# Two counters for the results of expert tiles, and attention work moved to other slots

### Which function is being tuned?

```python
x = x + 0.5 * prototypes(norm(x))      # top 2 of 32 low-rank experts
x = x + sparse_attention(norm(x))      # window, compressed and selected keys
x = x + 0.5 * prototypes(norm(x))
x = x + 0.5 * moe(norm(x))             # top 2 of 8 experts, 128 -> 512 -> 128, relu
x = x + latent_attention(norm(x))      # 8 heads, keys and values from a latent of 32
x = x + 0.5 * moe(norm(x))
```

### Which lines change?

Results have one counter for odd and one for even tiles, so the scatter of tile n waits for that of n-2; targets of padding rows are limited to one of two dummy areas by the tile's parity. The table of tiles is made right after the last positions, with its prefix sum as one product with a triangular constant and a reduction; the weights of the first two tiles are loaded before the rows are all scattered. The first item of the attention is combined on DVE. Attention constants are set once the last yT is there. In the attention the value matmuls stand in the second or third quarter and the sums in the fourth; the latent rows come three slots later and the first division one slot earlier. Some buffers have other places in SBUF.

```diff
-NRES = NPLACE + TS
+NRES = NPLACE + 2 * TS
+NOWHERE = 2 ** 20
...
+C_TRI = C_FOUR + 2 * NCMP
+NCONST = C_TRI + E * E
...
+    c[:, C_TRI:C_TRI + E * E] = np.tri(E).reshape(-1)
...
+        def results_out(n):
+
+            return 16 * T * (n // 2 + 1)
...
-            def load_tile(r, j):
+            def load_weights(r, j):
...
+            def load_rows(r, j):
+                n = r * NT + j
...
+                def all_scattered(k):
+                    sp.wait_ge(scattered[k], 128 * len(range(k, NB, NL)) * (r + 1))
+
+
+                if r == 0:
+                    all_scattered(0)
+                for j in range(2):
+                    load_weights(r, j)
                 for k in range(NL):
-                    done = [b for b in range(NB) if b % NL == k]
-                    sp.wait_ge(scattered[k], 128 * len(done) * (r + 1))
+                    all_scattered(k)
                 for j in range(NT):
-                    load_tile(r, j)
-                sp.wait_ge(y_out, 16 * T * NT * (r + 1))
+                    if j >= 2:
+                        load_weights(r, j)
+                    load_rows(r, j)
+                for n in ((r + 1) * NT - 1, (r + 1) * NT - 2):
+                    sp.wait_ge(y_out[n % 2], results_out(n))
...
-                    if n > 0:
-                        pool.wait_ge(y_out, 16 * T * n)
+                    if n >= 2:
+                        pool.wait_ge(y_out[n % 2], results_out(n - 2))
                     for t in range(T):
                         nc.gpsimd.indirect_dma_start(
                             out=yrow,
                             out_offset=bass.IndirectOffsetOnAxis(ap=goal[:, n % TRING, t:t + 1], axis=0),
-                            in_=yt[:, n % 2, t, :], in_offset=None).then_inc(y_out, 16)
+                            in_=yt[:, n % 2, t, :], in_offset=None).then_inc(y_out[n % 2], 16)
...
-                pool.wait_ge(gathered[b % 2], 32 * (b // 2 + 1))
-                rows_of = gy[:, b % 2]
-                for k in range(2):
-                    for t in range(T):
-                        i = nc.gpsimd.tensor_scalar(rows_of[:, k, t, :], rows_of[:, k, t, :], gk[:, b, k, t:t + 1], None, ALU.mult)
-                i.then_inc(combined, 1)
-                for k in range(2):
-                    pool.wait_ge(combined, 3 * b + 1 + k)
-                    nc.gpsimd.tensor_tensor(x[:, b], x[:, b], rows_of[:, k], ALU.add).then_inc(combined, 1)
+
+                if b > 0:
+                    pool.wait_ge(gathered[b % 2], 32 * (b // 2 + 1))
+                    rows_of = gy[:, b % 2]
+                    for k in range(2):
+                        for t in range(T):
+                            i = nc.gpsimd.tensor_scalar(rows_of[:, k, t, :], rows_of[:, k, t, :], gk[:, b, k, t:t + 1], None,
+                                                        ALU.mult)
+                    i.then_inc(combined, 1)
+                    for k in range(2):
+                        pool.wait_ge(combined, 3 * b + 1 + k)
+                        nc.gpsimd.tensor_tensor(x[:, b], x[:, b], rows_of[:, k], ALU.add).then_inc(combined, 1)
                 yield from idle(25 - 14)
                 pool.wait_ge(norm["m_"].xn_ready, T * (b + 1))
-                nc.gpsimd.tensor_tensor(x[:, b], x[:, b], over_tiles(bOb[:], D), ALU.add).then_inc(bO_ready, 1)
+                nc.gpsimd.tensor_tensor(x[:, b], x[:, b], over_tiles(bOb[:], D), ALU.add).then_inc(bias_ready, 1)
...
-                yield from idle(3)
+                yield from idle(6)
...
-                yield from idle(6 + POST_AT - LEAD + 7)
+                yield from idle(3 + POST_AT - LEAD + 7)
...
-                if t == 3 and values_at(u) is not None:
+
+                if values_at(u) is not None and t == (2 if values_at(u)[1] == 0 else 1):
                     q, k = values_at(u)
                     pe.wait_ge(p_ready, H1 * T * b + (q * T + k + 1) * HQ)
                     if q == 0 and k == 0:
@@ -1082,6 +1111,8 @@
                         pe.wait_ge(oT_ready, NQ * b + q)
                     for i in range(HQ):
                         mm(ps[DC * i:DC * (i + 1), 4, :], ckt[:, a, k, :], PT[:, k % 2, i, :], k == 0, k == T - 1)
+                if t == 3 and values_at(u) is not None:
+                    q, k = values_at(u)
                     for i in range(HQ):
                         m = mm(ps[DC * i:DC * (i + 1), 5, :], ones[:, 0:DC], PT[:, k % 2, i, :], k == 0, k == T - 1)
...
+                if b == NB - 1:
+                    tile_table(r)
...
-                dve.wait_ge(gk_ready, NB * (r + 1))
...
-                nc.vector.tensor_copy(last[:, 0:1], ntile[:, 0:1])
-                link(nc.vector.tensor_scalar(jump[:], ntile[:], float(-TS), float(CAP), ALU.mult, ALU.add))
-                for e in range(1, E):
-                    link(nc.vector.tensor_tensor(last[:, e:e + 1], last[:, e - 1:e], ntile[:, e:e + 1], ALU.add))
-                link(nc.vector.memset(jump[:, E - 1:E], BIG))
+                nc.vector.tensor_scalar(jump[:], ntile[:], float(-TS), float(CAP), ALU.mult, ALU.add)
+                link(nc.vector.tensor_tensor(upto_e[:], ntile[:].unsqueeze(1).to_broadcast([P, E, E]),
+                                             const[:, C_TRI:C_TRI + E * E].rearrange("p (a b) -> p a b", a=E), ALU.mult))
+                nc.vector.memset(jump[:, E - 1:E], BIG)
+                link(nc.vector.tensor_reduce(last[:], upto_e[:], X, ALU.add))
...
-                        dve.wait_ge(y_out, 16 * T * (n - TRING + 1))
-                    nc.vector.tensor_copy(goal[:, n % TRING, :], xt[:, n % TRING, :, D].bitcast(U32))
+                        dve.wait_ge(y_out[n % 2], results_out(n - TRING))
+                    nc.vector.tensor_tensor(goal[:, n % TRING, :], xt[:, n % TRING, :, D].bitcast(U32),
+                                            place[:, 2 * NB + 1 + n % 2, :], ALU.min)
...
-                        dve.wait_ge(y_out, 16 * T * (n - 1))
+                        dve.wait_ge(y_out[n % 2], results_out(n - 2))
...
-                dve.wait_ge(y_out, 16 * T * NT)
+                dve.wait_ge(yT_ready, NT)
...
+                if b == 0:
+                    dve.wait_ge(gathered[0], 32)
+                    combine(0, gy[:, 0]).then_inc(combined, 3)
...
-                yield
+                yield from idle(3)
...
-                yield from idle(5 + 41)
+                yield from idle(3 + 40)
                 divide(b, 0)
-                yield from idle(POST_AT - LEAD - 40)
+                yield from idle(POST_AT - LEAD - 39)
...
-    place.append(NPLACE + np.arange(P)[:, None] * T + np.arange(T)[None])
+    place.append(np.full((P, T), NOWHERE))
+    for odd in range(2):
+        place.append(NPLACE + odd * TS + np.arange(P)[:, None] * T + np.arange(T)[None])
```

More of the change, by code:

```diff
@@ L162 @@
 C_FOUR = C_BASE + E
-NCONST = C_FOUR + 2 * NCMP
+C_TRI = C_FOUR + 2 * NCMP
+NCONST = C_TRI + E * E
 DELTA_W = 2 * TOPK
@@ L276, in build @@
         full = sb("full", [P, E, CAP // TS])
-        jump = sb("jump", [P, E])
+        jump, upto_e = sb("jump", [P, E]), sb("upto_e", [P, E, E])
         after, hop = sb("after", [P, NT, E]), sb("hop", [P, NT, E])
-        place = sb("place", [P, NB * 2 + 1, T], U32)
+        place = sb("place", [P, NB * 2 + 3, T], U32)
         tabf, tab = sb("tabf", [P, 2, NT]), sb("tab", [P, 2 * NT], I32)
@@ L381, in build @@
             wt, bcol = sb("wt", [P, TRING, WCOLS], F32R), sb("bcol", [P, TRING, FC + 1])
-            xt, yt = sb("xt", [P, TRING, T, RW]), sb("yt", [P, 2, T, D])
-            goal = sb("goal", [P, TRING, T], U32)
+            xt = sb("xt", [P, TRING, T, RW])
             xTh, xTl = sb("xTh", [P, 2, S], F32R), sb("xTl", [P, 2, S], F32R)
-            hf, hh, hl = sb("hf", [P, 2, S]), sb("hh", [P, 2, FC, S], F32R), sb("hl", [P, 2, FC, S], F32R)
+            hf = sb("hf", [P, 2, S])
+            yt, goal = sb("yt", [P, 2, T, D]), sb("goal", [P, TRING, T], U32)
             yT = sb("yT", [P, 2, S])
+            hh, hl = sb("hh", [P, 2, FC, S], F32R), sb("hl", [P, 2, FC, S], F32R)
         with ExitStack() as scope:
+            ks, cqs = sb("ks", [KS, 2, H1, S], F32R), sb("cqs", [KS, 2, 3, S], F32R)
+            kT = sb("kT", [P, 2, S])
+            inv0, off, onum = sb("inv0", [P, S]), sb("off", [P, S]), sb("onum", [P, S])
+            gy = sb("gy", [P, 2, 2, T, D])
+            oT = sb("oT", [P, NQ, S])
+            cqT, cqR = sb("cqT", [3 * DC, S]), sb("cqR", [3 * DC, S], F32R)
+            kR = sb("kR", [KS, S], F32R)
+            ckt = sb("ckt", [P, 2, T, DC])
+            nm = sb("nm", [P, 2, NQ, T, HQ])
+            PT = sb("PT", [P, 2, HQ, S])
             mlane, glane = Lane("m_", bank=SIDE), Lane("g_", bank=SIDE)
@@ L391, in build @@
             glane.xn_again = sb("g_xn_again", [P, T, RW])[:]
[L392 to L400, removed]
         with ExitStack() as scope:
@@ L440, in build @@
             sem("pTs_psum"), sem("pTs_ready"))
```

(21 more changed lines are left out.)

### Where does the old version spend its time?

The page is one execution under the profiler, slowest core; times in us unless marked ns, Lnnn a source line. Parts: engine busy times, 40 slices in busy tenths (PEclk is TensorE's granted clock), DMA queues, the critical chain, the costliest instruction groups (busy, mean ns, idle before and its releaser), DMA issues.

```text
span 1654.2 us, 20320 instructions
## 1 busy us (share of the span) xinstructions
PE 1251.0 (76%) x6546; PEld 811.7 (49%) x6546; DVE 976.1 (59%) x3210; ACT 654.6 (40%) x1473; POOL 452.1 (27%) x520
## 2 busy tenths in 40 slices
PE   4778787887888754888827978888888796488880
PEld 2556565665666543666603333333333343366660
DVE  3666867767666443666627566657556563366654
ACT  1232332422323213666603544444445443366660
POOL 1133022010220221444543124132242012144551
PEclk9768897988989766999958989989989897699995
DMA  9843920000000004555310000000000000455535
GB/s 331 294 136 127 370 73 14 1 14 1 14 14 1 14 13 160 200 196 192 131 54 13 13 14 13 21 19 13 1 13 14 1 14 13 157 201 198 192 133 166
DMA packets 79369, 147.07 MB, mean 89 GB/s; under 512 B 15616, under 2 KB 41120, under 8 KB 73248
## 3 DMA queue, kind: packets, MB, share of 16 engines
q1 hardware_dynamic: 69280, 125.25, 22.2%
q0 software_dynamic: 9984, 20.53, 3.6%
HBM read 80.41 MB, written 65.34 MB: 88 GB/s over the span
## 4 chain that ended last, share of the span: by engine, by line
PE 57%; DVE 23%; issue 7%; ACT 5%; DMA 4%; POOL 3%; SPq 1%; POOLq 0%; DVEq 0%; ACTq 0%
PE ps L702 51%; PE ps L705 6%; DVE nm L1851 3%; POOL yrow L663 2%; DMA yrow<-yt,goal 2%; ACT light_arena L1182 1%; DVE light_stats L1392 1%; DVE light_arena L1415 1%; DVE light_arena L1453 1%; POOL xrow L632 1%; DVE ks L1859 1%; ACT light_arena L1145 1%; DVE light_arena L1417 1%; DMA gz<-yrow 1%; DVE oT L1795 1%
## 5 line engine op out<-in xcount | busy, mean ns | idle before, releaser
L1851 DVE TENSOR_REDUCE nm<-ps 128x1 f32<-128x512 f32 x256 | 172.4, 687 | 176.0 <-PE ps L702 175.2
L663 POOL DMA_INDIRECT yrow<-yt,goal x184 | 181.0, 984 | 235.0 <-DMA yrow<-yt,goal 125.0
L1324 ACT ACTIVATE PT<-ps 128x512 f32<-128x512 f32 x256 | 147.8, 595 | 222.1 <-PE ps L702 221.6
L1729 DVE TENSOR_TENSOR hl<-hf,hh 128x512 fp32r<-128x512 f32 x184 | 129.1, 701 | 107.2 <-ACT hh L1241 104.1
L1234 ACT ACTIVATE hf<-ps,bcol 128x512 f32<-128x512 f32 x184 | 126.7, 688 | 119.7 <-PE ps L702 68.7
L702 PE MATMUL ps<-xTh,wt 128*128 128x512 f32 x368 | 131.0, 438 | 49.8 <-issue 46.7
L702 PE MATMUL ps<-ks,cqs 102*128 102x512 f32 x256 | 127.3, 503 | 9.2 <-DVE ks L1859 8.4
L702 PE MATMUL ps<-cqs,ks 102*128 102x512 f32 x256 | 119.3, 473 | 7.4 <-ACT cqs L1335 4.1
L702 PE MATMUL ps<-hh,wt 128*128 128x512 f32 x368 | 117.9, 402 | 0.0
L702 PEld LDWEIGHTS ps<-ks,cqs 102*128 102x128 f32 x256 | 51.8, 202 | 97.3 <-issue 67.9
L702 PEld LDWEIGHTS ps<-pA,light_arena 128*128 128x128 f32 x512 | 78.8, 223 | 41.0 <-issue 30.8
(11 more groups left out here) (324 smaller groups left out, 2489.5 us busy)
## 6 DMA issues: line engine op xcount, KB each, us to landing
wt<-wsplit SPq DMA_DIRECT2D x46, 1024.0 KB, 4.9
xrow<-empty SPq DMA_DIRECT2D x2, 16770.0 KB, 50.6
xt<-xrow SPq DMA_DIRECT2D x46, 258.0 KB, 4.6
wsplit<-split SPq DMA_DIRECT2D x16, 512.0 KB, 2.9
stage<-in_w_dram SPq DMA_DIRECT2D x16, 256.0 KB, 3.6
gy<-yrow SPq DMA_DIRECT2D x16, 256.0 KB, 3.3
gz<-yrow SPq DMA_DIRECT2D x16, 256.0 KB, 4.9
yrow<-yt,goal POOLq DMA_INDIRECT x184, 3.6
```

Source lines behind the costliest of these rows:

```text
L663: nc.gpsimd.indirect_dma_start(out=yrow, out_offset=bass.IndirectOffsetOnAxis(ap=goal[:, n % TRING, t:t + 1], axis=0), in_=yt[:, n % 2, t, ...
L1324: nc.scalar.activation(PT[:, k % 2, t, :], ps[:, RING_BANKS[tile_n[1, n] % RING], :], ACT.Exp).then_inc(p_ready, 1)
L1729: nc.vector.tensor_tensor(hl[:, n % 2, c, :], hf[:, k % 2, :], hh[:, n % 2, c, :].bitcast(F32), ALU.subtract).then_inc(hl_ready, 1)
L1851: nc.vector.tensor_reduce(nm[:, a, h // HQ, t, h % HQ:h % HQ + 1], ps[:, RING_BANKS[tile_n[0, n] % RING], :], X, ALU.max, negate=True).the ...
```

### How long did it take before?

| what | before |
|---|---|
| median of 3 runs (lowest to highest) | 1658.82 us (1653.46 to 1662.57) |
| the profiled execution, its span | 1656.0 us, 1654.2 us |
| busy: PE, DVE, ACT, POOL | 1251.0, 976.1, 654.6, 452.1 us |
| share of the chain: PE, DVE, issue, DMA, POOL | 57%, 23%, 7%, 4%, 3% |
| result scatter (L663), one issue on POOL | 984 ns, x184 |
| POOL idle ahead of the scatters, of that for landing ones | 235.0 us, 125.0 us |
| scores to maxima (L1851) on DVE | 172.4 us, x256 |
| granted TensorE clock, 640 to 700 us and 700 to 1360 us | 0.90, 0.90 |

### What did the forecast say?

The prediction took result scatters to pace the expert stages and TensorE to limit the attention. Gains of 40 (expert stages), 4 (weights and table), 5 (first item) and 13 (attention) sum to 62 us: 1597 us, range 1574 to 1622.

### Did it help?

Faster: a run takes 0.71% less time than it did.

The changed kernel takes 1642.7 us, the median of 20 runs (1630.85 to 1657.08), beside 1655.44 us (1642.66 to 1662.57) for the kernel before in as many. The ratio is 0.9929, with a 95% interval of 0.9909 to 0.9949: 0.7% faster, where 3.7% was forecast. One of the 20 executions, 1657.08 us, was in a slower state and is left out of the ratio. The profiled execution took 1646.08 us, its span is 1644.5 us.

What follows compares the result with a forecast made beforehand.

Steps and rivals of the forecast that it cites:

- the attention: Attention between the expert stages, limited by TensorE: about 18 us of waits removed, division wait up to 5 longer, net 13 us.
- the expert stages: Two stages of 23 tiles, paced by the scatter of results: two counters gain 20 us per stage, 40 for both.
- The values: Attention: values done before the transposes of the maxima help remove half the waits; the 9.0 us division wait may grow by 5.
- The latent rows: Attention: three slots more before the latent rows, with the early values, remove about half of two waits, some 18 us.
- the steps become free: Expert stages: steps averaging 7.93 us fall to the unhindered 7.07; 0.85 us for each of some 20, 17 us per stage.
- the drain: End of each expert stage, where GpSimd works off queued tiles: 3 us gained per stage.
- Weights and table early: Weights fetched and table made while rows are still being scattered: each expert stage starts about 2 us sooner, 4 us together.
- The first item on VectorE: After the first expert stage: eight VectorE operations of 0.29 us replace GpSimd's scaling and adds, 5 us gained on the path.

### Why was the prediction wrong?

The forecast was 62 us faster, 1597 us. Measured were 12.7 us, 1642.7 us. The direction held; the attention came out with the wrong sign and the expert stages with half the gain. In the two profiled executions the attention missed its forecast by 33 us (13 us shorter forecast, 20.4 us longer measured) and the expert stages by 19 us (40 forecast, 21.2 measured).

**Main cause: two of the three moves inside the attention cost more than the third gains.** With the value matmuls back beside the sums and the division back in its old slot, the rest of the change left as it is, the kernel took 1606.3 us, ratio 0.969 to the kernel before. So by the medians these two moves give back about 36 us of the 49 that the rest gains. The attention, 555.4 us before the change, takes 539.9 us without them and 575.7 us with them. Of these 35.8 us, 19.2 are busy time of TensorE (448.1 to 467.3 us) and 16.6 its idle time.

**The values.** The step that failed: early values were to help take off half of TensorE's waits ahead of the latent rows (`cqT`) and ahead of the turning of the row maxima (`ks`), and to lengthen its wait for the division (`oT`) by 5 us at most. Moved alone in the kernel before, they made the attention 35.4 us longer and the kernel 1684.1 us, ratio 1.0165. The wait for `oT` grew by 19.0 us, that for `ks` did not fall (17.6 to 19.4 us), and that for `cqT` went (18.9 to 0.8 us), so TensorE's idle time as a whole stayed (105.4 to 102.7 us). The loss is 38.1 us more busy time for the same matmuls, and most of it is the clock: TensorE was busy at the low clock level for 175.7 us of this attention, 103.1 before. In that run a group of four value matmuls, by the median time to the next instruction, took 1.87 us at the low level and 1.00 at the high one; at that ratio, 72.6 us more at the low level cost an estimated 34 us. The split itself costs little: four value and four sum matmuls took 0.88 + 0.97 us together and 1.00 + 1.00 us apart by medians, 0.15 us or 9.6 us in 64 pairs; by means at the high level it is 0.05 us, 3 us in all. The prediction counted only waits and reckoned TensorE's busy time as fixed. Why the clock was low for longer with no more idle time is not shown; what the traces show is that between 900 and 1340 us of the span the clock fell 16 times before and 24 times with the values moved, each time in or shortly after a wait of TensorE of 1.1 to 2.9 us.

**The division.** The prediction had no term for its move by one slot. In that slot of VectorE's stream it overtakes the step that finds the best two experts for the item before, and TensorE waits for that step's row maxima (`g_pm`). Moved alone in the kernel before it took 10.5 us from the wait for `oT` (13.1 to 2.6 us) but put 17.7 us on the wait for `g_pm` (10.2 to 27.9 us); the attention became 11.3 us longer and the kernel took 1668.4 us, ratio 1.0074. With it put back in the changed kernel the attention was 10.2 us shorter and the kernel took 1629.2 us.

**The latent rows.** Mechanism right: the wait for `cqT` went from 18.9 us to 0, also where the values and the division stood in their old places. There the attention was 15.5 us shorter than before. That this is near the 18 us forecast, half of two waits, is partly luck: one wait went whole and the other stayed (17.6 to 18.0 us), and that for `oT` grew from 13.1 to 20.4 us. The move was not run alone, without the rest of the change.

**The expert stages.** Forecast 20 us each, measured 10.9 and 10.4. The step that failed: that the steps become free, 0.85 us each and 17 us per stage, when GpSimd no longer waits for the tile before. From the first copy of targets to the last, the gain was 6.0 us (172.4 to 166.4) in the first stage and 7.0 in the second; the drain behind gave 4.9 and 3.4 us, where 3 was forecast. The copy reuses a buffer of four, so it waits for the scatter of tile n-4 to land, before and after; two counters only took the queue ahead of that scatter away, and the wait in the first stage went from 13.2 to 9.0 us (655 to 835 us of the span). With eight buffers in the changed kernel it was 0.0, a step 7.05 us and a stage 177.8 us, 22.4 and 21.1 us under the kernel before: the forecast had the size of removing the wait, which the change does not do.

**Weights and table early.** Forecast 4 us, measured 1.1 and 0.6 from the issue of the last row scatter to the first turned rows (9.6 to 8.6 and 9.2 to 8.6 us). In the first stage the load of the rows was issued 0.8 us after that scatter had landed, not 3.2, and took 2.67 us, not 3.93. But the last row scatter landed in 5.04 us and 5.23 us, not 2.48 and 2.29, beside weight loads of 1 MB, and ate most of what the earlier loads gave.

**The first item on VectorE.** Forecast 5 us, measured 5.0.

### What carries over to other kernels?

Where items share in-order engines by slots, a move by one slot is first of all a change of order: write down which other item's step it overtakes, and what that step releases, before costing the wait it removes. A buffer that waits for a transfer to land is freed by more copies; letting the transfers overlap only shortened the queue here (a wait of 13.2 us fell to 9.0 by overlap and to 0.0 with eight buffers). And where TensorE's clock moves, its busy time is not a constant: here the move of the value matmuls left the idle time as it was, and the same matmuls were busy for 38.1 us more.

### What did the runs show of the hardware?

- With the same 2166 matmul records, the attention's busy TensorE time was 450.0 us at a mean granted clock of 0.89 in the kernel before and 488.1 us at 0.83 with the value matmuls moved alone. In the changed kernel, after a wait of 3.77 us for the row maxima, a value group took 1.94 us in place of 1.06, that is, the 1.2 GHz level after the 2.4 GHz one. The Trainium skill, "TensorE: Matmul & The Clock Gate", Part 1, says the same of the two levels: half of the pulses pass when the array idles, all when it is busy. The trace agrees, near 1.8 times as long.
- In the attention of the kernel before, between 900 and 1340 us of the span, no wait of TensorE was over 2.9 us, and yet the granted clock fell to the 1.2 GHz level 16 times.
- Row scatters of GpSimd land later beside loads of the sync engine: the last one took 2.3 to 2.7 us to land in the three runs with the old order of loads, and 4.5 to 5.6 us beside the first weight loads in the five runs with early weights. The Trainium skill, "DMA: Bandwidth & Descriptors", section "Issuing engines are not separate DMA queues", says that transfers of all issuing engines interleave on the same 16 DMA engines; the longer landing beside the loads agrees with it.
